# Two cross-attention layers with two experts: sorting all tokens at once, masks by row groups, and a new order of work

**Trace summary.** One profiled execution on the slowest core, in us unless ns is written; L12 is line 12 of the kernel. 1 busy time (PEld: TensorE's weight loads), 2 busy tenths in 40 slices (PEclk: granted clock), 3 DMA queues, 4 the chain that ended last, 5 costly groups with the idle time before them and its releaser, 6 DMA issues.

```text
span 335.4 us, 6252 instructions
## 1 busy us (share of the span) xinstructions
PE 309.4 (92%) x2520; PEld 205.8 (61%) x2520; DVE 181.6 (54%) x323; ACT 125.0 (37%) x257; POOL 82.0 (24%) x118
## 2 busy tenths in 40 slices
PE   7799999997899999999997898899999999899993
PEld 3588585642765775665463655555666688667783
DVE  0677886976537336781795029868422243352341
ACT  1353331210664751318324862351566312232210
POOL 5011537601513520112000053800100014821112
PEclk9999999999999999999999999999999999999998
DMA  7999200000000000000000001100000001100000
GB/s 265 331 414 423 90 2 0 0 0 3 0 4 0 4 0 2 1 2 2 0 33 0 2 3 45 51 0 2 13 2 2 31 6 61 58 24 2 7 26 32
DMA packets 8556, 16.28 MB, mean 49 GB/s; under 512 B 2894, under 2 KB 5584, under 8 KB 8144
## 3 DMA queue, kind: packets, MB, share of 16 engines
q1 hardware_dynamic: 6128, 12.79, 10.2%
q0 software_dynamic: 1216, 2.11, 2.1%
q10 hardware_dynamic: 1184, 0.98, 1.1%
HBM read 14.04 MB, written 2.37 MB: 49 GB/s over the span
## 4 chain that ended last, share of the span: by engine, by line
PE 74%; DVE 7%; DMA 6%; ACT 5%; issue 3%; POOL 1%; SPq 1%; POOLq 0%; DVEq 0%
PE wide L1052 68%; DMA near<-in_near 3%; ACT probs L716 2%; PE wide L1088 2%; DMA token_at<-token_ids,place_int 2%; DVE mx L917 2%; DMA rows_of<-token_at 2%; PE wide L1382 2%; DVE mx L922 1%; PE wide L1253 1%; SPq L508 1%; ACT squares L671 1%; DVE negmax L936 1%; PE wide L1204 1%; DVE X L886 1%
## 5 line engine op out<-in xcount | busy, mean ns | idle before, releaser
L716 ACT ACTIVATE probs<-wide 128x1024 f32<-128x1024 f32 x56 | 54.5, 1026 | 30.5 <-PE wide L1052 30.5
L1052 PE MATMUL wide<-w_up,TVL 128*128 x160 | 50.3, 457 | 2.9 <-DVE mx L922 1.5
L922 DVE TENSOR_REDUCE mx<-wide 128x4 f32<-128x1024 f32 x32 | 37.9, 1220 | 13.8 <-PE wide L1052 13.7
L1052 PE MATMUL wide<-home,near 32*128 32x256 f32 (+2 forms) x528 | 40.1, 375 | 4.7 <-DVE mx L917 1.8
L1052 PE MATMUL wide<-qkv,TVL 128*128 128x512 f32 (+1 forms) x128 | 43.2, 487 | 0.0
L1052 PEld LDWEIGHTS wide<-w_up,TVL 128*128 128x128 f32 x160 | 28.9, 190 | 17.8 <-issue 5.6
L917 DVE TENSOR_REDUCE mx<-wide 128x4 f32<-128x1024 f32 (+1 forms) x24 | 28.2, 1218 | 13.8 <-PE wide L1052 13.8
L1052 PE MATMUL wide<-near,home 32*128 32x512 f32 (+1 forms) x256 | 31.7, 574 | 3.3 <-ACT V L737 1.6
L612 POOL TENSOR_SCALAR_AFFINE_SELECT probs<-probs 128x512 f32<-128x512 f32 (+1 forms) x24 | 18.6, 786 | 61.6 <-ACT probs L716 61.6
L1052 PEld LDWEIGHTS wide<-home,near 32*128 32x128 f32 (+1 forms) x528 | 23.5, 185 | 16.4 <-issue 5.9
L1052 PEld LDWEIGHTS wide<-qkv,TVL 128*128 128x128 f32 x128 | 23.8, 190 | 13.9 <-issue 11.9
(11 more groups left out here) (139 smaller groups left out, 445.1 us busy)
## 6 DMA issues: line engine op xcount, KB each, us to landing
w_up<-in_up SPq DMA_DIRECT2D x2, 1380.0 KB, 17.6
near<-in_near SPq DMA_DIRECT2D x4, 384.0 KB, 6.8
qkv<-in_qkv SPq DMA_DIRECT2D x2, 768.0 KB, 13.1
w_down<-in_down SPq DMA_DIRECT2D x1, 1536.0 KB, 22.0
X<-in_x SPq DMA_DIRECT2D x4, 256.0 KB, 12.1
x_rows<-X SPq DMA_DIRECT2D x4, 256.0 KB, 2.1
norm_w<-in_norm_w SPq DMA_DIRECT2D x1, 512.0 KB, 9.1
probs<-in_mask SPq DMA_DIRECT2D x1, 512.0 KB, 10.8
```

Source lines behind the costliest of these rows:

```text
L716: act.activation(probs[slot][:], wide[place[scores, b, u // 2][u % 2 * 2] // 2][:], ACT.Exp).then_inc(done[name].sem, 1)
L922: dve.tensor_reduce(mx[:, b, n, 2 * hf:2 * hf + 2, 2 * ip:2 * ip + 2], wide[place["p1c", b, u // 2][u % 2 * 2] // 2][:].rearrange("p (j h ...
L1052: return nc.tensor.matmul(out, lhsT, rhs, start=start, stop=stop, skip_group_check=True, **kw)
```

**Timings so far.**

| | before |
|---|---|
| time, median of 3 runs (lowest to highest) | 337.34 us (336.61 to 338.1) |
| the profiled execution: time, span | 337.1 us, 335.4 us |
| PE busy in the span | 309.4 us (92%) |
| DVE, ACT, POOL busy | 181.6, 125.0, 82.0 us |
| granted TensorE clock, mean | 0.997 |
| chain that ended last | PE 74%, DVE 7%, DMA 6%, ACT 5% |

**Reference program.**

```python
x = _L0(x, ctx, ...)                     # cross-attention over ctx, gate, rmsnorm
vm = expert_mask(mask)[..., None]        # token and its successor both have type 1
h = rms_norm(x, ln_in_w)
q, k, v = split(where(vm, h @ v_qkv, h @ l_qkv))       # 16 heads of 16, rotary on q and k
x = x + where(vm, ctx @ v_dense, ctx @ l_dense)        # ctx: causal softmax attention
x = x + sdpa(rms_norm(x, ln_post_cross_w) @ cq_w, ck, cv, causal=False) @ cdense_w
mi = rms_norm(x, ln_post_attn_w)
v_out = silu(mi @ v_gate) * (mi @ v_up) @ v_down       # 256 -> 688 -> 256
l_out = silu(mi @ l_gate) * (mi @ l_up) @ l_down
out = x + where(vm, v_out, l_out)
```

**Modification.** All 1024 tokens are sorted together, into nine pieces of 128. `NEEDS` says for each piece how many batches must be done before it; new steps on VectorE (`turns`) put the pieces that fill up first at the front. The gather takes its row numbers as they are, so that the step that subtracted a group's offset goes; the read of the row numbers becomes a step of SyncE's list. The mask is added by products on 32 rows: for each of four blocks of 32 keys and each of the four row groups, one product with a picking matrix. The order of work gets new weights and counts a change between full products and products on 32 rows or 32 columns as 0.2 us of TensorE, and the planned durations of steps are changed.

```diff
-GROUP = 2
-UNITS = GROUP * S // P + 1
+UNITS = BATCH * S // P + 1
+NEEDS = (1, 2, 2, 3, 3, 4, 4, 4, 4)
...
-    out[:, C_MQ:C_MQ + P] = np.where(i[None, :] > i[:, None], NEG, 0.0)
+    row = i[:, None] % 32
+    for r in range(4):
+        out[:, C_PQ + P * r:C_PQ + P * r + P] = np.where(row == 31, i[None, :] < 32 * r, i[None, :] == 32 * r + row)
+    out[:, C_MQ:C_MQ + 32] = np.where((row == 31) | (i[None, 0:32] > row), NEG, 0.0)
...
-START = {"first": (-67.0, 35.2, -17.3, 24.6), "qkv": (-82.2, 15.0, 5.3, 138.4), "self": (-25.5, -4.5, -41.8, 74.0), "cross": (-78.5, 26.3, 38.8, 89.9), "mlp": (-77.8, 61.7, 187.9, 130.6)}
-PULL = 0.01
+START = {"first": (30.8, 44.5, 60.3, 49.5), "qkv": (8.6, -44.8, 85.7, 179.5), "self": (-68.8, -10.2, 24.9, 49.6), "cross": (-25.7, -21.7, 39.7, 20.5), "mlp": (86.0, 76.2, 103.7, -17.8)}
+SOONER = {"cctxT": 11.0, "nms.out": -11.0, "pvc": 12.0, "rotate": -24.0, "p1s": -28.0, "nmc.out": -29.0, "pvs": 32.0, "kT": -39.0, "qT": -50.0, "ckv": 52.0, "s0.norm": -57.0, "up": 58.0, "unheads": 59.0, "miT": 59.0, "down": 59.0, "hT": -63.0, "s0.max": -65.0, "am": 72.0, "square2": 81.0, "cctxT.out": -88.0, "nT.out": -89.0, "am.out": -104.0, "hs.out": -105.0, "norm1": -105.0, "nmc": -106.0, "cv.out": -107.0, "cctx.out": -131.0, "maxs": -138.0, "square3": 164.0, "scale0": -166.0, "dense": -177.0}
+PULL = 0.005
+KINDS = {**dict.fromkeys(("p1s", "p2s", "p1c", "p2c"), 32), **dict.fromkeys(("pvs", "pvc"), 1)}
+CHANGE = 0.2
...
-        for u in range(UNITS):
-            at_once = [("store", b - k, 0) for k in range(GROUP)] if u == 0 else []
-            one("gather", POOL, 1.3, *at_once, ("rows", -1, 0), j=u)
+    for u in range(UNITS):
+        piece("gather", POOL, 1.3, ("store", NEEDS[u] - 1, 0), ("rows", -1, 0), *([("square3", u - 5)] if u >= 5 else []), j=u)
...
-            start = max(at, clock[w["engine"]], got[1], min(slot_free.values()) if w["slot"] else 0.0)
+            change = CHANGE if w["engine"] == PE and KINDS.get(key[0]) != kind else 0.0
+            start = max(at, clock[w["engine"]] + change, got[1], min(slot_free.values()) if w["slot"] else 0.0)
...
+            def turns(_, __):
+
+                n = BATCH * NT
+                no, unit = by_rank[:, R_NO:R_ALL], by_rank[:, R_UNIT:R_VFULL]
+                so_far = wide_by(counts[:, 1, 4 + NT - 1:4 + n - 1:NT], [P, BATCH - 1, UNITS])
+                v_full, l_full = (by_rank[:, at:at + (BATCH - 1) * UNITS].rearrange("p (a u) -> p a u", u=UNITS) for at in (R_VFULL, R_LFULL))
+                dve.tensor_tensor(full[:], so_far, v_full, ALU.is_ge)
+                step(dve.tensor_tensor(is_full[:], so_far, l_full, ALU.is_le))
+                step(dve.tensor_tensor(full[:], full[:], is_full[:], ALU.add))
+                step(dve.tensor_reduce(which[:, 0], full[:].rearrange("p a u -> p u a"), AX_X, ALU.add))
+                step(dve.scalar_tensor_tensor(which[:, 1], which[:, 0], -16.0, no, ALU.mult, ALU.add))
+                step(dve.tensor_tensor(by_turn[:], each(which[:, 1], UNITS), wide_by(which[:, 1], [P, UNITS, UNITS]), ALU.is_lt))
+                step(dve.tensor_reduce(turn_of[:], by_turn[:], AX_X, ALU.add))
+                step(dve.tensor_tensor(moved[:, 1:], turn_of[:], no, ALU.subtract))
+                step(dve.tensor_tensor(which[:, 0], moved[:, 1:], moved[:, 0:UNITS], ALU.subtract))
+                step(dve.tensor_tensor(by_turn[:, 0:n], wide_by(place_of[:], [P, n, UNITS]), each(unit, n), ALU.is_ge))
+                step(dve.tensor_tensor(by_turn[:, 0:n], by_turn[:, 0:n], each(which[:, 0], n), ALU.mult))
+                step(dve.tensor_reduce(is_l[:], by_turn[:, 0:n], AX_X, ALU.add))
+                step(dve.scalar_tensor_tensor(place_of[:], is_l[:], float(P), place_of[:], ALU.mult, ALU.add))
+                step(dve.tensor_scalar(whose[:, 0], unit, counts[:, 1, 3 + n:4 + n], None, ALU.is_ge))
+                step(dve.tensor_tensor(by_turn[:], wide_by(no, [P, UNITS, UNITS]), each(turn_of[:], UNITS), ALU.is_equal))
+                step(dve.tensor_tensor(by_turn[:], by_turn[:], each(whose[:, 0], UNITS), ALU.mult))
+                step(dve.tensor_reduce(whose[:, 1], by_turn[:], AX_X, ALU.add))
+                dve.tensor_copy(whose_int[:], whose[:, 1])
+                dve.tensor_copy(place_int[:], place_of[:]).then_inc(done["turns"].sem, 1)
...
-            def expert_of(g, u):
+            def expert_of(u):
...
+            def causal(out):
+
+                for r in range(4):
+                    for j in range(4):
+                        mask = rows(maskq, j).rearrange("p (o k) -> p o k", o=1).to_broadcast([32, out[j].shape[1], 32])
+                        last = mm(out[j][:, :, 32 * r:32 * r + 32], rows(pickq, j)[:, P * r:P * r + P], mask, False, r == 3)
+                return last
...
-                    for j in range(4):
-                        last = mm(out[j].rearrange("p (h k) -> p h k", h=4), identb, spread(maskq, 4), False, True)
+                    last = causal([o.rearrange("p (h k) -> p h k", h=4) for o in out])
...
-                    for j in range(4):
-                        last = mm(out[j].rearrange("p (h k) -> p h k", h=2)[:, :, P:S], identb, spread(maskq, 2), False, True)
+                    last = causal([o.rearrange("p (h k) -> p h k", h=2)[:, :, P:S] for o in out])
```

More of the change, by code:

```diff
@@ L139, in plan @@
         at = LOADED["in"][b]
-        stage[0] = "first"
+        stage[0] = ("first", b)
         one("y", PE, 0.86, take=1, at=at)
@@ L148, in plan @@
         one("pT.out", ACTE, 0.6, "pT", ends=["pT"])
-        one("am", PE, 0.86, "pT.out", take=1)
+        one("am", PE, 0.95, "pT.out", take=1)
         one("am.out", DVE, 0.42, "am", ends=["am"])
@@ L155, in plan @@
         one("rstd0", POOL, 1.0, "square0")
-        one("scale0", DVE, 0.8, "rstd0")
+        one("scale0", DVE, 0.9, "rstd0")
         one("square1", ACTE, 0.9, "scale0")
         one("rstd1", POOL, 1.0, "square1")
-        one("norm1", DVE, 0.8, "rstd1")
+        one("norm1", DVE, 0.9, "rstd1")
         one("nT", PE, 0.44, "norm1", take=1)
         one("nT.out", DVE, 1.4, "nT", ("masks", -1, 0), ends=["nT"])
-        stage[0] = "qkv"
+        stage[0] = ("qkv", b)
         for n in range(NT):
@@ L172, in plan @@
         one("k.out", ACTE, 1.2, "kT", ends=["kT"])
-        stage[0] = "self"
+        stage[0] = ("self", b)
         for u in range(6):
             if u % 2 == 0:
-                one("p1s", PE, (1.95, 1.55, 1.55)[u // 2], "q.out", "k.out", j=u // 2, quad=True)
+                one("p1s", PE, (1.1, 1.0, 1.0)[u // 2], "q.out", "k.out", j=u // 2, quad=True)
             one("maxs", DVE, 1.25, ("p1s", u // 2), j=u, ends=[("p1s", u // 2, u % 2 * 2), ("p1s", u // 2, u % 2 * 2 + 1)])
-        one("splits", DVE, 0.5, ("maxs", 5))
+        one("splits", DVE, 0.65, ("maxs", 5))
         one("nms", PE, 0.22, "splits", take=1)
@@ L182, in plan @@
             if u % 2 == 0:
-                one("p2s", PE, (1.5, 1.25, 1.25)[u // 2], "nms.out", "v.out", j=u // 2, quad=True)
+                one("p2s", PE, (1.3, 1.1, 1.1)[u // 2], "nms.out", "v.out", j=u // 2, quad=True)
             one("exps", ACTE, 1.05, ("p2s", u // 2), j=u, slot=True, ends=[("p2s", u // 2, u % 2 * 2), ("p2s", u // 2, u % 2 * 2 + 1)])
@@ L186, in plan @@
         for c in range(2):
-            one("pvs", PE, 1.45, "v.out", ("sels", 0), ("sels", 1), ("sels", 2 + 2 * c), ("sels", 3 + 2 * c), j=c, take=1,
+            one("pvs", PE, 1.25, "v.out", ("sels", 0), ("sels", 1), ("sels", 2 + 2 * c), ("sels", 3 + 2 * c), j=c, take=1,
                 ends=[("exps", u, None) for u in ((2, 3), (0, 1, 4, 5))[c]])
             one("hs.out", (ACTE, DVE)[c], 0.65, ("pvs", c), j=c, ends=[("pvs", c, 0)])
-        one("unheads", PE, 0.9, ("hs.out", 0), ("hs.out", 1), pair=True)
+        one("unheads", PE, 0.88, ("hs.out", 0), ("hs.out", 1), pair=True)
         one("ctx.out", DVE, 1.2, "unheads", ends=[("unheads", 0, 0), ("unheads", 0, 1)])
@@ L195, in plan @@
         one("dense.out", DVE, 0.7, "dense", ends=["dense"])
-        stage[0] = "cross"
+        stage[0] = ("cross", b)
         one("ckv", PE, 0.86, ("p2s", 2), take=2, at=at)
@@ L201, in plan @@
         one("rstd2", POOL, 1.0, "square2")
-        one("norm2", DVE, 0.8, "rstd2")
+        one("norm2", DVE, 0.9, "rstd2")
         one("ciT", PE, 0.44, "norm2", take=1)
         one("ciT.out", ACTE, 0.6, "ciT", ends=["ciT"])
-        one("cq", PE, 0.97, "ciT.out", take=1, at=LOADED["late"])
+        one("cq", PE, 0.88, "ciT.out", take=1, at=LOADED["late"])
         one("cq.out", ACTE, 0.38, "cq", ends=["cq"])
@@ L208, in plan @@
             if u % 2 == 0:
-                one("p1c", PE, 1.1, "cq.out", "ck.out", j=u // 2, quad=True)
+                one("p1c", PE, 0.87, "cq.out", "ck.out", j=u // 2, quad=True)
             one("maxc", DVE, 1.25, ("p1c", u // 2), j=u, ends=[("p1c", u // 2, u % 2 * 2), ("p1c", u // 2, u % 2 * 2 + 1)])
-        one("splitc", DVE, 0.5, ("maxc", 7))
+        one("splitc", DVE, 0.65, ("maxc", 7))
```

(107 more changed lines are left out.)

209 lines of the change are left out of this document (97 added, 112 removed).

**Predicted.** TensorE was taken to bound the kernel, busy 309.4 of 335.4 us. 337.3 less 8.6 (piece) and 5.0 (masks) gave 323.7; with 3 us for order and filled waits, the forecast was 320.5 us, range 312.5 to 327.5.

**After the run.** Faster: a run takes 5.4% less time than it did.

The changed kernel took 318.88 us (median; 318.46 to 319.32) against 336.98 us: a ratio of 0.9458, with a 95% interval of 0.9428 to 0.9488, or 18.1 us less. The span of the profiled execution fell from 335.4 to 316.2 us, by 19.2 us.

The account below looks back on a forecast made before the run.

Parts of the forecast that it names:

- The piece: Feed-forward tail on TensorE: sorting all 1024 tokens at once makes nine pieces out of ten, minus 8.6 us.
- Where the piece is saved: End of the kernel: tail shrinks to four pieces; five others remain as filling for waits in batches two to four.
- The masks: Mask products on TensorE in each batch: small products replace the full identity, 1.24 us less each, 5.0 over four batches.
- The order: Whole sequence: products of one kind kept together and pieces filling TensorE's idle time after the first batch, 3 us for both.
- the rival: In the batches: new order leaves TensorE waiting some 15 us more for maxima and exponentials, 340 us; chance of slower 0.04.
- The sort's steps on VectorE: In the sort: some 18 more small VectorE steps, early and mostly beside TensorE; no time given.

**Why the time was forecast well, and what was off in the sum.**

The forecast was 320.5 us as the sum of three gains: 8.6 us for one feed-forward piece less, 5.0 us for masks on 32 rows, and about 3 us for the new order; 337.3 less these is 320.7. The kernel took 318.88 us against 336.98.

The main cause of the gain is that work was taken off TensorE, which bounds the kernel, in an order that doesn't turn the freed time into waits. TensorE's busy time fell by 14.2 us (309.4 to 295.2): 8.5 us are the products and transposes of the tenth piece, 4.9 us the masks. Its idle time fell by 5.0 us (26.0 to 21.0). With the old sequence and the work still taken off, the kernel took 327.35 us: a ratio to before of 0.9664, where the changed kernel beside it on the same chip had 0.9423. So the work taken off gives a little over half of the gain by itself, and the new order the rest.

- **The piece: right.** A piece was priced at 8.6 us from the last five, which ran nearly back to back. With a tenth piece put back and the sequence of all else held, the kernel took 327.42 us against 318.75 on the same chip: 8.7 us, with TensorE idle for 21.0 us in both.
- **Where the piece is saved: not as described.** The end was to shrink to four pieces, with five left to fill waits. In fact the up products of six pieces stand behind the last batch's projection, where five and a half stood before, with six down products instead of eight. This end only fell from 61.2 to 56.1 us; the other 14.1 us of the span were gained before it. The first piece is taken 13.7 us earlier and no more: the first up product moved from 215.66 to 201.96 us, although one stored batch is enough for it; that batch is stored later, at 182.3 instead of 169.3 us.
- **The masks: TensorE's time right, their worth to the whole kernel too high.** The step that missed is that these 5.0 us were taken off the kernel's time in full, without asking what the new form costs elsewhere. TensorE's mask time fell by 4.9 us, and with the old masks put back the kernel took 3.7 to 4.9 us longer from the first layer's first addition to the last batch's store. But its whole time was 322.06 us, 1.4 to 3.2 us more than the changed kernel's (1.4 to 2.5 by the ratios to before, 3.2 by the times, on different chips), as its first addition began at 25.2 instead of 26.7 us. The picking matrices raise the first transfer of constants from 128 to 336 KB, and a product of the first stage that waits for another input came at 18.81 instead of 17.38 us. The granted clock isn't the reason: over the first 20 us it was 0.91 in the changed kernel's profile and 1.00 with the old masks, but the changed kernel with a tenth piece had 1.00 there too, with the large constants, and began the addition at 26.8 us. Nor do the constants cost this by themselves: in the sequence of before the addition began at 22.2 us with the small ones, and at 22.2 and 22.3 us with the large ones. So if the larger transfer makes the loss, it does so only in the new order, which asks for that input earlier. That is argued from one profile with small constants in the new order, and the constants were not changed without the masks: the cause of the late start stays open.
- **The order: mis-sized.** It was put at 3 us, for fewer changes between kinds of products and for filled waits together; the rival, some 15 us of new waits and 340 us, did not come. With the batches in the sequence of before, and the nine pieces and the new masks kept, the kernel took 327.35 us, 8.6 us more than the changed one; by the profiles 5 to 6 us of the difference lie in the batches, the rest in an end whose sequence was adapted by hand. In that kernel TensorE idles for 28.0 us, as against 26.0 in the kernel before, and between 40 us and the last projection's end for 14.3 us, as against 14.4: taking work out of the old order shortened TensorE's busy time, and not its waits in sum. In the changed kernel the idle time between 40 us and the last projection is 8.2 us. Against the kernel with the old sequence its waits are shorter, in the largest group for exponentials 0.7 us instead of 3.9, and for maxima 1.5 instead of 3.7.
- **The sort's steps on VectorE: partly on the path.** They were expected mostly beside TensorE. They form one chain of 4.3 us, and in the changed kernel TensorE waits 2.1 us for the next batch's normed input, which VectorE computes right behind this chain:

```profile
30.39 0.18 DVE L1016 TENSOR_TENSOR full<-counts,by_rank 128x27 f32<-128x27 f32 x1
...
34.14 0.24 DVE L1032 TENSOR_REDUCE whose<-by_turn 128x9 f32<-128x81 f32 x1
...
34.49 0.16 DVE L1034 CAST place_int<-place_of 128x8 int32<-128x8 f32 x1
34.56 0.87 DVE L896 SCALAR_TENSOR_TENSOR home<-X,rstd,norm_w 128x256 f32<-128x256 f32 x2
```

```profile
35.49 0.66 PE L1113 MATMUL wide<-const,home 128*128 128x128 f32 x4 [2.07 <-DVE home L896]
```

The first fence is VectorE's timeline of the changed kernel (start, duration, line, operation, out<-in), the second TensorE's. In a kernel with the old sequence of the batches, where these steps stood ahead of a gate's input, TensorE waited 3.6 us for that input. With them moved to where VectorE idles, the kernel took 327.35 us instead of 333.08 (on another chip; the profiled spans differ by 2.8 us).

So the sum came out near the measured time through two errors that cancel, which is luck: the masks 1.8 to 3.6 us too high, the order 2 to 5.6 us too low. The sort's steps, which stand in the way for 2.1 us, were put at nothing. The effects taken from the changed kernel one at a time are 8.7 us for the piece, 1.4 to 3.2 for the masks and 5.0 to 8.6 for the order, without and with the adapted end. Together they are 15 to 20.5 us, around the 18.1 us measured (a second measurement of the changed kernel, with its ratio of 0.9423, gives 19 to 20).

**What to carry to other kernels.**

Where one engine is nearly always busy, price a change by that engine's time, but ask of every saving what it costs elsewhere: constants that a cheaper form needs may be loaded when the kernel is waiting for its first inputs. Here the first addition came 1.1 to 1.6 us later with the larger constants in the new order, and no later in the old one. A static order is part of the price: work taken out of an order made for more of it can leave the waits as they were, so undo the work and the order separately, and hold the sequence fixed when you do, as a rescheduled list mixes the two (some 14 us instead of 8.7 for the same piece).

**What the runs showed of the hardware.**

From its start to the start of the next product, a set of 16 mask products of 64 columns on four groups of 32 rows took 0.12 us when the next product also worked on 32 rows (104.10 to 104.22), and 0.22 to 0.30 us when a full product followed (67.21 to 67.43, 62.34 to 62.64); the estimate had been 0.24 for every mask. As an estimate from the differences, a change of kind costs about 0.1 to 0.2 us. The Trainium skill, "TensorEngine Tiling (Array Packing)", section "Tiling Modes", says that changing the tiling mode, unlike changing the tile, drains TensorE; the trace fits that, with these numbers; it does not show the drain itself.

The small steps of the sort take 0.16 to 0.18 us over 8 or 9 elements a partition (one of them 0.23) and 0.24 over 81, so about ten times the elements cost half as much again, and a chain of them is priced by its count: 19 steps in 4.3 us. The Trainium skill, "VectorE: DVE Perf Modes", section "The TRN2 errata", says that operations with sources in SBUF pay a fixed extra cost for each instruction; these durations show such a fixed part, and not what causes it.
